# Projections of an attention layer: column groups for the features, four transpose banks, a two-step modulation and an earlier first load

### Which function is being tuned?

```python
# x: (4, 1024, 512) f32, U, V: (512, 32), resp_w: (512, 32)
basis = gram_schmidt(U) @ gram_schmidt(V).T
feats = (x @ basis) @ basis.T[:, :32]
x = x + strength * (feats @ resp_w.T + resp_b + safety_bias)      # strength: one number per batch
...
scale, shift = split(silu(sin_emb(timestep)) @ W_ada + b_ada)
x = layernorm(x) * (1 + scale) + shift
q, k, v = x @ Wq + bq, x @ Wk + bk, x @ Wv + bv                   # 512 -> 512 each, 16 heads of 32
ctx = softmax(q @ k.T / sqrt(32) + bias, masked) @ v              # bias: (4, 16, 1024, 1024) f32
x = x + ctx @ Wo + bo
out = x + gelu(layernorm(x) * g2 + beta2 @ W1 + b1) @ W2 + b2
```

### Which lines change?

The first input block is loaded by the conditioning stage. The input transposes go to four banks instead of two. The features are four products of 32 columns, each in a column group of its own, which ScalarE copies out and a further product with a 0/1 matrix adds up over the groups, one output later; what follows it moves one output later too. The modulation is two operations per tile instead of three, and the first block's modulated rows are transposed tile by tile.

```diff
@@ conditioning, load queue and GpSimd
             load_w(5)
+            sp.dma_start(keep["x"][:, :, :], io["x"][0].rearrange("(n t p) d -> n p t d", t=NT, p=P)[0]).then_inc(keep["x_in"], 16)
...
+            link(pool.memset(keep["fold"][:, :], 0.0))
+            for n in range(1 - P // R, P // R):
+                link(pool.affine_select(out=keep["fold"][:, :], in_=keep["fold"][:, :], compare_op=ALU.not_equal, fill=1.0,
+                                        base=n * R, pattern=[[-1, P]], channel_multiplier=1))
@@ projections, TensorE
             def transpose_x(n, c):
...
-                if c < 2:
-                    at_least(pe, lo_set, KC * (n - 1) + c + 1)
-                else:
-                    pe.wait_ge(xt_set, KC * n + c - 1)
+                at_least(pe, lo_set, KC * (n - 1) + c + 1)
                 for t in range(NT):
-                    last = pe.transpose(p_t[c % 2][:, t * P:(t + 1) * P], x[:, t, c * P:(c + 1) * P], ident)
+                    last = pe.transpose(xm_bank[c][:, t * P:(t + 1) * P], x[:, t, c * P:(c + 1) * P], ident)
...
                 for c in range(KC):
-                    last = pe.matmul(p_feat[:, :], keep["m4"][:, c, :], xt[:, c, :], start=c == 0, stop=c == KC - 1)
-                last.then_inc(feat_ps, 1)
+                    last = pe.matmul(p_feat[c * R:(c + 1) * R, :], keep["m4"][:, c, 0:R], xt[:, c, :], start=True, stop=True)
+                last.then_inc(part_ps, 1)
+
+            def fold(n):
+                pe.wait_ge(part_set, n + 1)
+                pe.matmul(p_feat[:, :], keep["fold"][:, :], part, start=True, stop=True).then_inc(feat_ps, 1)
...
@@ front, TensorE
                 features(n)
+                fold(n)
...
-                for c in range(KC):
-                    transpose_xm(n, c)
+                for t in range(NT):
+                    pe.wait_ge(xm_set, t + 1)
+                    for c in range(KC):
+                        last = pe.transpose(xm_bank[c][:, t * P:(t + 1) * P], y[:, t, c * P:(c + 1) * P], ident)
+                        if t == NT - 1:
+                            last.then_inc(xmt_ps, 1)
@@ slot, TensorE
-                    if 2 <= i < 2 + NT:
-                        response(m + 1, i - 2)
+                    if i == 2:
+                        fold(m + 1)
+                    if 3 <= i < 3 + NT:
+                        response(m + 1, i - 3)
@@ ScalarE
+            def empty_part(n):
+                act.wait_ge(part_ps, n + 1)
+                act.activation(part, p_feat[:, :], ACT.Copy).then_inc(part_set, 1)
...
+                    if i == 1 and not last:
+                        empty_part(m + 1)
@@ VectorE
             def modulate(n, t):
...
-                dve.tensor_scalar(y[:, t, :], y[:, t, :], meanvar[:, t, 0:1], rstd[:, t, 1:2], ALU.subtract, ALU.mult).then_inc(ln_set, 1)
-                dve.wait_ge(ln_set, tile)
-                dve.tensor_tensor(y[:, t, :], y[:, t, :], cond[:, 0:D], ALU.mult).then_inc(scaled_set, 1)
+                dve.wait_ge(stats_set, tile)
+                dve.scalar_tensor_tensor(y[:, t, :], y[:, t, :], meanvar[:, t, 0:1], cond[:, 0:D], ALU.subtract, ALU.mult).then_inc(scaled_set, 1)
+                dve.wait_ge(rstd_set, tile)
                 dve.wait_ge(scaled_set, tile)
-                dve.tensor_tensor(y[:, t, :], y[:, t, :], cond[:, D:2 * D], ALU.add).then_inc(xm_set, 1)
+                dve.scalar_tensor_tensor(y[:, t, :], y[:, t, :], rstd[:, t, 1:2], cond[:, D:2 * D], ALU.mult, ALU.add).then_inc(xm_set, 1)
...
-                    if i == 1:
+                    if i == 2:
                         cut_features(m + 1)
-                    if 2 <= i < 2 + NT:
-                        condition(m + 1, i - 2)
-                    if 4 <= i < 4 + NT:
-                        modulate(m + 1, i - 4)
+                    if 3 <= i < 3 + NT:
+                        condition(m + 1, i - 3)
+                    if 5 <= i < 5 + NT:
+                        modulate(m + 1, i - 5)
```

More of the change, by code:

```diff
@@ L475, in projections @@
         k = Scope(nc, ctx, "a_")
-        x = k.sb("x", [P, NT, D])
+        x, x_in = keep["x"], keep["x_in"]
         wo_raw = k.sb("wo_raw", [P, KC, D])
         xt = k.sb("xt", [P, KC, TB])
+        part = xt[:, 0, :]
         feat = k.sb("feat", [P, TB], F32R)
@@ L502, in projections @@
         xm_bank = p_t + p_resp
-        x_in, cond_in, bias_in, bqk_in = k.sem("x_in"), k.sem("cond_in"), k.sem("bias_in"), k.sem("bqk_in")
+        cond_in, bias_in, bqk_in = k.sem("cond_in"), k.sem("bias_in"), k.sem("bqk_in")
         mask_in, mask_out = k.sems("mask_in", 2), k.sems("mask_out", 2)
@@ L508, in projections @@
         xs_set, y_set, bn_set, stats_set, eps_set, rstd_set = (k.sem(n) for n in ("xs_set", "y_set", "bn_set", "stats_set", "eps_set", "rstd_set"))
-        ln_set, scaled_set, xm_set, xo_set, xmt_ps, hi_set, lo_set = (
-            k.sem(n) for n in ("ln_set", "scaled_set", "xm_set", "xo_set", "xmt_ps", "hi_set", "lo_set"))
+        scaled_set, xm_set, xo_set, xmt_ps, hi_set, lo_set = (
+            k.sem(n) for n in ("scaled_set", "xm_set", "xo_set", "xmt_ps", "hi_set", "lo_set"))
         out_ps, qk_act, qk_lo, v_set, bq_set, mask_set = (k.sem(n) for n in ("out_ps", "qk_act", "qk_lo", "v_set", "bq_set", "mask_set"))
         wo_in, wo_hi, wo_lo = k.sem("wo_in"), k.sem("wo_hi"), k.sem("wo_lo")
+        part_ps, part_set = k.sem("part_ps"), k.sem("part_set")
+        k.taken.append(x_in)
         ctx.callback(k.close)
@@ L565, in slot @@
                     store_xo(m + 1)
-            load(0)
             sp.dma_start(cond[:, :], scratch["cond"][0].partition_broadcast(P)).then_inc(cond_in, 16)
@@ L638, in features @@
                 for c in range(KC):
-                    last = pe.matmul(p_feat[:, :], keep["m4"][:, c, :], xt[:, c, :], start=c == 0, stop=c == KC - 1)
-                last.then_inc(feat_ps, 1)
+                    last = pe.matmul(p_feat[c * R:(c + 1) * R, :], keep["m4"][:, c, 0:R], xt[:, c, :], start=True, stop=True)
[3 more added lines that the diff above has]
+                pe.matmul(p_feat[:, :], keep["fold"][:, :], part, start=True, stop=True).then_inc(feat_ps, 1)
             def response(n, t):
                 pe.wait_ge(feat_set, n + 1)
-                if t < 2:
-                    at_least(pe, lo_set, KC * n - 1 + t)
-                else:
+                if t >= 2:
                     pe.wait_ge(y_set, NT * n + t - 1)
@@ L736, in empty_xt @@
                 at_least(act, feat_ps, n)
-                act.activation(xt[:, c, :], p_t[c % 2][:, :], ACT.Copy).then_inc(xt_set, 1)
+                act.activation(xt[:, c, :], xm_bank[c][:, :], ACT.Copy).then_inc(xt_set, 1)
+            def empty_part(n):
+                act.wait_ge(part_ps, n + 1)
+                act.activation(part, p_feat[:, :], ACT.Copy).then_inc(part_set, 1)
             def high(n, par, c):
@@ L746, in front @@
                     empty_xt(n, c)
+                empty_part(n)
                 for c in range(KC):
@@ L812, in modulate @@
                 tile = NT * n + t + 1
+                dve.wait_ge(stats_set, tile)
+                dve.scalar_tensor_tensor(y[:, t, :], y[:, t, :], meanvar[:, t, 0:1], cond[:, 0:D], ALU.subtract, ALU.mult).then_inc(scaled_set, 1)
                 dve.wait_ge(rstd_set, tile)
-                dve.wait_ge(stats_set, tile)
-                dve.tensor_scalar(y[:, t, :], y[:, t, :], meanvar[:, t, 0:1], rstd[:, t, 1:2], ALU.subtract, ALU.mult).then_inc(ln_set, 1)
-                dve.wait_ge(ln_set, tile)
-                dve.tensor_tensor(y[:, t, :], y[:, t, :], cond[:, 0:D], ALU.mult).then_inc(scaled_set, 1)
                 dve.wait_ge(scaled_set, tile)
-                dve.tensor_tensor(y[:, t, :], y[:, t, :], cond[:, D:2 * D], ALU.add).then_inc(xm_set, 1)
+                dve.scalar_tensor_tensor(y[:, t, :], y[:, t, :], rstd[:, t, 1:2], cond[:, D:2 * D], ALU.mult, ALU.add).then_inc(xm_set, 1)
             def low(n, par, c):
@@ L1675, in build_stages @@
         keep["cx_in"] = k.sems("cx_in", 2)
+        keep["x_in"] = k.sem("x_in")
         with ExitStack() as early:
@@ L1678, in build_stages @@
             keep["m4"] = e.sb("m4", [P, KC, P])
+            keep["fold"] = e.sb("fold", [P, P])
+            keep["x"] = e.sb("x", [P, NT, D])
             keep["rw"] = e.sb("rw", [P, D], F32R)
```

### Where does the old version spend its time?

How to read it: one execution, slowest core, us unless ns; L and a number is a source line. 1 busy time by engine, 2 the same in 40 slices (tenths; PEclk the granted TensorE clock), 3 DMA queues, 4 the chain that set the end, 5 groups by cost and what they waited for, 6 DMA issues and landing times. The chain is left out here.

```text
span 2363.9 us, 45390 instructions
## 1 busy us (share of the span) xinstructions
PE 2251.6 (95%) x14661; PEld 1693.0 (72%) x14725; DVE 1612.3 (68%) x2869; ACT 1245.6 (53%) x2194; POOL 1175.0 (50%) x707
## 2 busy tenths in 40 slices
PE   7499999789999999999999999789999999999999
PEld 1377777557777777777777777567888888888887
DVE  6467667279999999999999999555444444444443
ACT  2134344378888989988888898432121212112121
POOL 4333333299998999899989998110101010010100
PEclk9799999899999999999999999999999999999999
DMA  6389989899999999999999999332211111111110
GB/s 240 104 289 329 324 298 330 321 406 349 347 351 373 347 347 342 378 343 349 338 368 368 341 343 328 91 117 72 67 63 49 49 40 58 39 59 62 40 36 18
DMA packets 242688, 538.37 MB, mean 228 GB/s; under 512 B 29741, under 2 KB 82989, under 8 KB 242618
## 3 DMA queue, kind: packets, MB, share of 16 engines
q1 hardware_dynamic: 231256, 519.83, 60.8%
q10 hardware_dynamic: 11362, 17.67, 2.2%
HBM read 419.94 MB, written 117.47 MB: 227 GB/s over the span
## 5 line engine op out<-in xcount | busy, mean ns | idle before, releaser
L1006 POOL TENSOR_TENSOR b_bias<-b_bias,b_mask 128x1024 f32<-128x1024 f32 x448 | 946.3, 2154 | 110.4 <-DMA b_mask<-mask_scratch 66.8
L1166 DVE CUSTOM_DVE_ANT_0 b_bias<-b_p_s,b_bias 128x1024 f32<-128x1024 f32 x512 | 619.9, 1211 | 30.1 <-POOL b_bias L1006 18.4
L1104 ACT ACTIVATE b_prob<-b_bias,b_negmax 128x1024 f32<-128x1024 f32 x512 | 588.6, 1150 | 91.6 <-DVE b_negmax L1166 81.4
L1043 PEld LDWEIGHTS b_p_t<-k_ident,b_prob 128*128 128x128 f32 x4096 | 474.6, 141 | 180.7 <-issue 106.1
L1043 PE MATMUL b_p_t<-k_ident,b_prob 128*128 128x128 f32 x4096 | 587.3, 276 | 1.7 <-ACT b_probt L1113 1.6
L1550 ACT ACTIVATE f_act_f<-f_p_h,f_b 128x512 f32<-128x512 f32 x128 | 88.0, 688 | 627.9 <-PE f_p_h L1460 625.0
L1175 DVE COPY b_probt<-b_p_t 128x512 f32<-128x512 f32 x512 | 352.5, 689 | 63.8 <-PE b_p_t L1043 63.0
L1024 PE MATMUL b_p_s<-b_key,b_q 128*128 128x512 f32 x1024 | 365.5, 438 | 21.3 <-DMA b_q<-q_scratch 14.5
L1385 POOL TENSOR_TENSOR f_ht_f<-f_y,f_b 128x512 f32<-128x512 f32 x32 | 41.1, 1284 | 683.1 <-DVE f_y L1578 639.3
L1113 ACT ACTIVATE b_probt<-b_p_t 128x512 f32<-128x512 f32 x512 | 297.4, 581 | 7.6 <-PE b_p_t L1043 7.6
L1057 PE MATMUL b_p_pair<-b_probt,b_val 128*32 128x256 f32 x4096 | 274.3, 386 | 1.1 <-DVE b_ctxn L1190 1.1
(11 more groups left out here) (207 smaller groups left out, 2731.3 us busy)
## 6 DMA issues: line engine op xcount, KB each, us to landing
b_bias<-in_fside_Bx16xSxS SPq DMA_DIRECT2D x512, 512.0 KB, 5.9
b_key<-k_scratch SPq DMA_DIRECT2D x64, 512.0 KB, 6.1
b_q<-q_scratch SPq DMA_DIRECT2D x64, 512.0 KB, 7.0
q_scratch<-a_out_hi SPq DMA_DIRECT2D x64, 256.0 KB, 2.4
q_scratch<-a_out_lo SPq DMA_DIRECT2D x64, 256.0 KB, 2.4
k_scratch<-a_out_hi SPq DMA_DIRECT2D x64, 256.0 KB, 3.8
k_scratch<-a_out_lo SPq DMA_DIRECT2D x64, 256.0 KB, 3.8
c_xin<-in_x SPq DMA_DIRECT2D x4, 2048.0 KB, 13.2
```

What stands on the lines that cost most here:

```text
L1006: pool.tensor_tensor(bias[:, buf, :], bias[:, buf, :], mask[:, r, :], ALU.add).then_inc(masked, 1)
L1043: last = pe.transpose(bank[:, c * P:(c + 1) * P], prob[:, j % NPROB, kc * P:(kc + 1) * P], keep["ident"][:, :])
L1104: act.activation(prob[:, j % NPROB, :], bias[:, j % NBIAS, :], ACT.Exp, bias=negmax[:, h % 2, col:col + 1], scale=-1.0, accum_out=total[:, ...
L1166: dve.tensor_tensor_reduce(bias[:, j % NBIAS, :], p_s[j % 2][:, :], bias[:, j % NBIAS, :], -1.0, NO_KEY, ALU.add, ALU.min, negmax[:, h % 2 ...
```

### How long did it take before?

| what | value |
|---|---|
| median of three runs | 2366.19 us (2365.77 to 2368.32) |
| the profiled execution's own time | 2365.71 us |
| its span in the trace | 2363.9 us |
| TensorE busy in the span | 2251.6 us (95%) |
| VectorE busy | 1612.3 us (68%) |
| ScalarE busy | 1245.6 us (53%) |
| GpSimd busy | 1175.0 us (50%) |
| mean granted TensorE clock | 0.981 |

### What was expected?

The prediction took TensorE to bound the projections, idling only for named waits. Its terms, 6.5 + 3 + 11 + 7 - 6, summed to about 21 us saved, giving 2345 us, range 2336 to 2358.

### What happened to the run time?

About level: a run takes 0.31% less time than it did.

The changed kernel takes 2360.36 us (median of 12 runs, 2357.86 to 2362.37), beside 2367.32 us for the kernel before in the same session. The ratio is 0.9969, with a 95% interval from 0.9961 to 0.9977: faster by 0.31%, about 7 us, where 21 us were forecast and 2358 us was the upper end of the range.

A forecast was written before the change was run, and what follows sets the result against it.

The forecast's parts named there:

- the earlier input: At the stage start, input transposes can begin near 74.5 instead of 81.04 with the block loaded earlier, saving about 6.5 us.
- the first block's modulation: First block, conditioned tile to modulated transposes: two VectorE passes per tile instead of three, transposes tile by tile, saving 3 us.
- the cheaper features: In the seven other blocks, feature products in four column groups plus the fold save 1.6 us a block, 11 in all.
- the input transposes that no longer wait: The input transposes' waits for their evacuation, 6.9 us, go; counted as 7 in the sum.
- the give-back at the wait for the modulated tiles: Features reach VectorE one output later, TensorE arrives 2.6 us earlier: an estimated 0.8 us a block lost, 6 in all.
- The rival named in the prediction: Modulation ends one output later in seven blocks, stretched VectorE operations, 20 us new waits: near 2374 us; chance of slower 0.06.

### Why was the prediction wrong?

The prediction summed 6.5 us for the earlier input, 3 for the first block's modulation, 11 for the cheaper features and 7 for the input transposes that no longer wait, less 6 us given back at the wait for the modulated tiles. All but the last came in about as put. The first output product stands at 103.22 us instead of 111.68 (8.5 us for 9.5: the input transposes start 5.8 us earlier and the way from the first conditioned tile to this product is 4.1 us shorter, but the way to that tile, with ScalarE's copy and the fold in it, is 1.4 us longer, which the prediction put at nothing). Features and fold take 18.6 us for eight blocks where the features took 28.9 (10.3 saved, for 11 in seven blocks). The 6.9 us of waits for the evacuated transposes are gone.

The Trainium skill puts the gain of four column tiles at up to 4 times ("TensorEngine Tiling (Array Packing)", Theoretical Speedup). The trace shows 3.4: four feature products of a block went from 3.60 to 1.06 us. Its section Performance Considerations warns that tiling does not speed up the emptying of the result. The trace agrees: VectorE's first operation on the features took 0.69 us before and 0.68 after. ScalarE's copy of 0.60 us came on top, and it was to have room for this copy that the fold was put one output later.

The step that failed is the give-back at the wait for the modulated tiles, put at "0.8 us a block, 6 in all" as an estimate without a sum behind it. It measured about 21 us. The wait for the modulated tiles grew from 5.6 to 15.9 us in the seven later blocks, 10 us. On top of that the transposes behind this wait slowed down, 25.4 us in seven blocks for about 15 before, 10 us more. The granted clock in such a stretch was 0.57, half speed for most of it, after a wait of 2.25 us; before the change it was 1.00 after a wait of 0.90 us. The Trainium skill has it that half rate is TensorE's resting state and that activity lifts it ("TensorE: Matmul & The Clock Gate", Part 1). The trace agrees: with products that nobody reads in the place of the wait, the transposes went back to 272 to 279 ns and a block became 1.5 us shorter. The length of the wait alone does not decide, though: in the kernel before with nothing but the shift, one wait of 3.74 us left the clock at 1.00.

The main cause is that the fold, and with it all that uses the features, was put one output later: with this shift taken back and the same work, the kernel took 2344.02 instead of 2360.36 us. The shift lies in a loop: transposes of modulated tiles, outputs, features, VectorE's chain (from the features to the last modulated tile), next transposes. A block took 17.1 us ahead of VectorE's chain and 26.9 us in it; after the change 19.8 and 24.5. The two-step modulation's 2.4 us were thus eaten whole, and the cheaper features and input transposes with them: a further output (about 2.8 us), the fold (0.9), 1.0 us in which VectorE made another low part first, and 1.5 us of slow transposes came to more than the 3.5 us that features and input transposes gave. Without the slow transposes this sum makes 18.3 us ahead of the chain; with useless products in the wait, at full clock, it measured 18.2. VectorE thus ended only some 1.2 us earlier in the turn, while TensorE's own way to the meeting point became about 2.6 us shorter, 1.6 by the features and 1.0 by the waits that are gone. The wait grew by the difference (10.3 us in seven blocks, 1.5 in each), and behind it stood the slow transposes. The forecast compared only how late TensorE and VectorE arrive at their meeting point. It did not add up the loop, in which everything TensorE puts ahead of the features delays VectorE, and with it the next block.

This was shown by moving it. With the fold in the same output and nothing shifted, at the same work, the kernel took 2344.02 us, 16 us below the changed one, and a block 42.1 us. With the features of before, no shift and the rest of the change kept, it took 2353.02 us. The shift alone, in the kernel before, cost 38 us (2404.08 us). The rival named in the prediction, a modulation that ends an output later in all seven blocks and makes 20 us of new waits, had the right mechanism and nearly the right size. Its 20 us taken off the 27.5 us of gains leave a kernel about 7 us faster, as measured; its end at 2374 us needs stretched operations of VectorE that eat the rest, which it did not price, and VectorE's chain became 2.4 us a block shorter. That the 7 us agree so well is luck: only 10 of the 21 us were waits, and the other 10 were transposes at the low clock, which neither the forecast nor the rival had.

### What carries over to other kernels?

Where two engines hand work to each other once per block, add up the whole turn from one meeting point to the next, and compare its sum with each engine's own work; a saving on either engine counts only if it is on that turn, and a delay of one slot counts in full in every block. Before a step is moved a slot later to hide a short copy (0.60 us here), look for a place for it inside the slot. Price a growing wait of TensorE with the clock that the work behind it is granted, not with the wait alone.

### What did the runs show that was not expected?

- Behind a wait of about 2.3 us per block the sixteen transposes took 400 to 409 ns each instead of about 290; filling the wait with 2.3 us of useless products made the kernel faster (ratio 0.9935 for 0.9969).
- The shift cost more than one output: in the kernel before, the part of the turn ahead of VectorE's chain grew by 6.2 us, not 2.8, as VectorE takes up the features only in the order of its program, 4.9 us after they were ready, and as the transposes slowed down (in the one block with the full clock it grew by 4.5 us).
- With the shift taken back, the next limit showed at once: the input blocks landed too late, by 7.3 us in six blocks. The buffer was free in time (last read at 170.33 us in one block), but SyncE issued the load only behind the block's stores of q and k, at 179.78.
